# Reordering all engine streams of an embedding tower around a first early chunk

### What is the reference?

```python
e = jnp.stack([tbl_0[ids[:, 0]], ..., tbl_38[ids[:, 38]]], axis=1)
s = jnp.sum(e, axis=-1)
z = s[:, _ROW] * s[:, _COL]          # np.triu_indices(39, k=1)
h = jnp.concatenate([z, dense_ctx], axis=1)
h = jnp.maximum(h @ W_top1 + b_top1, 0.0)    # 757 x 512
h = jnp.maximum(h @ W_top2 + b_top2, 0.0)    # 512 x 256
y = h @ W_top3                               # 256 x 1
```

### What does the change do?

The orders of ScalarE, VectorE and TensorE are rewritten. The front rows (chunk 0) are made before the sums of group 4. The products of the big fields for tiles 0 and 1, which were made for both tiles at once, are made first for tile 0 and later for tile 1, and chunks 1 and 2 of these tiles are turned, copied and multiplied one tile at a time. The late rows of groups 4 and 5 are made earlier, ScalarE's masks 4 to 7 stand ahead of the first gathered sums, and the four semaphores of the rows become one, counted up in order. `fill` calls are added, at the start (10 to 14) and between the first-layer blocks. VectorE's finish of a tile now stands between the steps of tile 3. The amount of arithmetic that is read does not change. The core of the diff, in the order ScalarE, VectorE, TensorE; of TensorE's list the start and all from the first turn on:

```diff
             onehots(0)
             onehots(1)
-            onehots(2)
+            make_onehot(2, 0)
             make_mask(0)
-            onehots(3)
+            make_onehot(2, 1)
             make_mask(1)
+            make_onehot(3, 0)
+            make_mask(2)
+            make_onehot(3, 1)
             copy_sums(0)
-            make_mask(2)
+            make_mask(3)
+            make_onehot(4, 0)
             copy_dense()
-            onehots(4)
+            make_onehot(4, 1)
+            copy_sums(1)
             make_onehot(5, 0)
-            copy_sums(1)
+            make_mask(4)
             make_onehot(5, 1)
+            make_mask(5)
             make_onehot(6, 0)
-            make_mask(3)
+            copy_sums(2)
             make_onehot(6, 1)
-            make_mask(4)
-            copy_sums(2)
             make_onehot(7, 0)
-            make_mask(5)
             copy_sums(3)
             make_mask(6)
+            copy_turned(0, z_t[:, 0, :], B)
+            make_mask(7)
+            copy_turned(1, z_t[:, 1, 0:P], P)
+            copy_sums(4)
+            copy_turned(2, z_t[:, 2, 0:P], P)
             sum_big(1, 0, 1)
-            make_mask(7)
-            copy_turned(0, z_t[:, 0, :], B)
-            sum_big(1, 1, 4)
-            copy_sums(4)
-            copy_turned(1, z_t[:, 1, 0:2 * P], 2 * P)
-            copy_turned(2, z_t[:, 2, 0:2 * P], 2 * P)
             copy_sums(5)
+            sum_big(1, 1, len(STEPS))
             copy_turned(3, z_t[:, 1, 2 * P:B], 2 * P)
-            copy_turned(4, z_t[:, 3, 0:2 * P], 2 * P)
+            copy_turned(4, z_t[:, 1, P:2 * P], P)
+            copy_turned(5, z_t[:, 2, P:2 * P], P)
             copy_sums(6)
-            copy_turned(5, z_t[:, 2, 2 * P:B], 2 * P)
+            copy_turned(6, z_t[:, 3, 0:2 * P], 2 * P)
             copy_sums(7)
-            copy_turned(6, z_t[:, 4, 0:2 * P], 2 * P)
-            copy_turned(7, z_t[:, 5, 0:2 * P], 2 * P)
-            for n in range(0, 2):
-                relu1(0, n, 0, 2 * P)
-            copy_tile(8, 2, 3, 6)
-            for n in range(2, NB1):
-                relu1(0, n, 0, 2 * P)
-            for n in range(NB1):
-                relu1(1, n, 2 * P, 3 * P)
-            copy_tile(9, 3, 3, 5)
-            copy_tile(10, 3, 5, 6)
-            for n in range(NB1):
-                relu1(2, n, 3 * P, 4 * P)
+            copy_turned(7, z_t[:, 4, 0:2 * P], 2 * P)
+            copy_turned(8, z_t[:, 2, 2 * P:B], 2 * P)
+            copy_turned(9, z_t[:, 5, 0:2 * P], 2 * P)
+            relu1(0, 0, 0, 2 * P)
+            relu1(0, 1, 0, 2 * P)
+            copy_tile(10, 2, 3, 6)
+            relu1(0, 2, 0, 2 * P)
+            relu1(0, 3, 0, 2 * P)
+            relu1(1, 0, 2 * P, 3 * P)
+            relu1(1, 1, 2 * P, 3 * P)
+            relu1(1, 2, 2 * P, 3 * P)
+            relu1(1, 3, 2 * P, 3 * P)
+            copy_tile(11, 3, 3, 5)
+            copy_tile(12, 3, 5, 6)
+            relu1(2, 0, 3 * P, 4 * P)
+            relu1(2, 1, 3 * P, 4 * P)
+            relu1(2, 2, 3 * P, 4 * P)
+            relu1(2, 3, 3 * P, 4 * P)
 
         @block.vector
         def _(dve):
...
             ALL, EARLY, LATE = slice(0, TILES), slice(0, 2), slice(2, TILES)
+            WITHIN = {5: (4, 6), 6: (6, 7)}
...
-            def big_early(g):
+            def big_front(t):
+
+                dve.wait_ge(big_summed[t], 1)
+                dve.wait_ge(s_copied, FRONT)
+                outer(slice(t, t + 1), early["big", "front"], NS, NBIG, 0, groups[FRONT][0]).then_inc(pairs_made, 1)
+
+            def bigs_among(t):
+
+                dve.wait_ge(big_summed[t], 1)
+                outer(slice(t, t + 1), early["mid"], NS + FIVE, NBIG - FIVE, NS, FIVE)
+                diagonals(slice(t, t + 1), early, ("fives",), NS, FIVE, 2).then_inc(pairs_made, 1)
+
+            def early_group(g, t0=0, t1=2):
+
                 f0, n = groups[g]
-                return outer(EARLY, early["big", g], NS, NBIG, f0, n)
+                tiles = slice(t0, t1)
+                for t in range(t0, t1):
+                    dve.wait_ge(big_summed[t], 1)
+                cross(tiles, early, g)
+                if g in WITHIN:
+                    within(tiles, early, *WITHIN[g])
+                outer(tiles, early["big", g], NS, NBIG, f0, n).then_inc(pairs_made, 1)
+
+            def late_group(g):
+                i = cross(LATE, late, g)
+                if g in WITHIN:
+                    i = within(LATE, late, *WITHIN[g])
+                i.then_inc(pairs_made, 1)
...
+            def all_steps(t):
+                dve.wait_ge(big_summed[t], 1)
+                for k in range(len(STEPS)):
+                    i = pair_step(t, k)
+                i.then_inc(pairs_made, 1)
+
+            def last_step(k):
+                dve.wait_ge(step_summed, k + 1)
+                pair_step(TILES - 1, k).then_inc(pairs_made, 1)
+
...
+            cut_low(1, 2)
+            split_mid(1)
             mask_picked(0)
             sum_rows(2, 0)
-            cut_low(1, 2)
-            split_mid(1)
             split_low(1)
             sum_rows(2, 1)
             mask_picked(1)
...
+            split_mid(3)
             mask_picked(2)
-            split_mid(3)
-            cross(ALL, early, 1)
             split_low(3)
             sum_big(0)
+            cross(ALL, early, 1)
             mask_picked(3)
             cross(ALL, early, 2)
+            cross(ALL, early, 3)
+            within(ALL, early, 0, FRONT).then_inc(pairs_made, 1)
             sum_rows(4, 0)
-            cross(ALL, early, 3)
-            within(ALL, early, 0, FRONT).then_inc(early_rows, 1)
             sum_rows(4, 1)
             split_mid(4)
+            bigs_among(0)
             split_low(4)
             sum_rows(5, 0)
+            big_front(0)
             mask_picked(4)
             sum_rows(5, 1)
             split_mid(5)
-            dve.wait_ge(big_summed[0], 1)
-            dve.wait_ge(big_summed[1], 1)
-            outer(EARLY, early["big", "front"], NS, NBIG, 0, groups[FRONT][0]).then_inc(early_rows, 1)
+            early_group(4, 0, 1)
             split_low(5)
-            outer(EARLY, early["mid"], NS + FIVE, NBIG - FIVE, NS, FIVE)
-            diagonals(EARLY, early, ("fives",), NS, FIVE, 2)
-            cross(EARLY, early, 4)
-            big_early(4).then_inc(early_rows, 1)
+            late_group(4)
             mask_picked(5)
+            late_group(5)
             sum_rows(6, 0)
-            cross(LATE, late, 4)
+            big_front(1)
             sum_rows(6, 1)
-            cross(LATE, late, 5)
-            within(LATE, late, 4, 6).then_inc(late_rows, 1)
+            bigs_among(1)
             split_mid(6)
-            cross(EARLY, early, 5)
-            within(EARLY, early, 4, 6)
-            big_early(5).then_inc(early_rows, 1)
+            early_group(4, 1, 2)
             split_low(6)
+            early_group(5)
+            mask_picked(6)
             sum_rows(7, 0)
-            mask_picked(6)
             split_mid(7)
             split_low(7)
-            cross(LATE, late, 6)
-            within(LATE, late, 6, 7).then_inc(late_rows, 1)
-            cross(EARLY, early, 6)
-            within(EARLY, early, 6, 7)
-            big_early(6).then_inc(early_rows, 1)
+            early_group(6)
+            late_group(6)
             mask_picked(7)
-            cross(EARLY, early, 7)
-            big_early(7).then_inc(early_rows, 1)
-            cross(LATE, late, 7)
+            late_group(7)
+            early_group(7)
+            split_b2()
             sum_big(2)
-            dve.wait_ge(big_summed[2], 1)
-            for k in range(len(STEPS)):
-                i = pair_step(2, k)
-            i.then_inc(third_rows, 1)
-            split_b2()
-            for k in range(len(STEPS)):
-                sum_step(k)
-                dve.wait_ge(step_summed, k + 1)
-                i = pair_step(TILES - 1, k)
-                if k % 2:
-                    i.then_inc(last_rows, 1)
-            for t in range(TILES):
-                finish(t)
+            all_steps(2)
+            sum_step(0)
+            last_step(0)
+            sum_step(1)
+            last_step(1)
+            finish(0)
+            sum_step(2)
+            last_step(2)
+            finish(1)
+            sum_step(3)
+            last_step(3)
+            finish(2)
+            finish(3)
...
             pe.wait_ge(filler_made, 1)
-            fill(10)
+            fill(14)
             pe.wait_ge(signs_in, 16)
             pe.wait_ge(bits_made, 1)
             spread(0)
             fill(3)
             spread_rows(1, 0)
...
-            pe.wait_ge(early_rows, 1)
+            pe.wait_ge(pairs_made, 1)
             turn(0, [(t, 0) for t in range(TILES)])
             pe.wait_ge(onehot_made, halves(NG))
             fill(3, low[NB1 - 1])
-            layer1_front(0, 1)
+            layer1_front(0, 2)
             pick(4)
-            layer1_front(1, 2)
+            layer1_front(2, 3)
+            pe.wait_ge(pairs_made, 3)
```

(159 more changed lines are left out.)

### What did one profiled run look like?

How to read it: one execution, slowest core, us unless ns; L and a number is a source line. 1 busy time by engine, 2 the same in 40 slices (tenths; PEclk the granted TensorE clock), 3 DMA queues, 4 the chain that set the end, 5 groups by cost and what they waited for, 6 DMA issues and landing times. The chain is left out here.

```text
span 67.5 us, 1038 instructions
## 1 busy us (share of the span) xinstructions
PE 61.5 (91%) x330; PEld 34.2 (51%) x330; DVE 42.1 (62%) x119; ACT 32.2 (48%) x76; POOL 39.5 (59%) x46
## 2 busy tenths in 40 slices
PE   3998799999999999919998989999999999999960
PEld 1322122322233233504327846678888998996930
DVE  1002598899999469990999999838963054321320
ACT  0703999989999765495211212113255642010600
POOL 6078778678688688687687788687688600000000
PEclk9999999999999999999999999999999999999999
DMA  0989999999999999999999992111101010000000
GB/s 0 210 279 349 363 391 420 387 376 389 374 395 398 380 374 385 393 377 374 358 384 375 361 298 60 19 33 35 19 19 39 19 19 0 0 0 0 0 0 1
DMA packets 6762, 14.60 MB, mean 216 GB/s; under 512 B 1891, under 2 KB 2534, under 8 KB 6758
## 3 DMA queue, kind: packets, MB, share of 16 engines
q1 hardware_dynamic: 5046, 13.21, 53.6%
q0 software_dynamic: 1280, 1.31, 7.1%
q10 hardware_dynamic: 432, 0.03, 0.4%
HBM read 14.55 MB, written 0.00 MB: 216 GB/s over the span
## 5 line engine op out<-in xcount | busy, mean ns | idle before, releaser
L257 POOL DMA_INDIRECT rows_b<-in_big_table,idx x40 | 38.4, 959 | 13.6 <-issue 11.9
L656 PE MATMUL bank<-z_t,w_s 128*128 128x256 f32 (+2 forms) x112 | 24.0, 357 | 1.7 <-ACT z_t L303 1.7
L406 DVE TENSOR_REDUCE parts<-table 128x20 f32<-128x1280 f32 (+2 forms) x15 | 20.2, 1347 | 2.6 <-DMA table<-in_small_tables 2.5
L617 PE MATMUL bank<-filler 128*128 128x512 bf16 x63 | 19.4, 421 | 1.1 <-DVE filler L371 1.1
L656 PEld LDWEIGHTS bank<-z_t,w_s 128*128 128x128 f32 x112 | 16.9, 190 | 4.7 <-issue 3.6
L271 ACT ACTIVATE onehot<-bank 128x1024 bf16<-128x1024 f32 (+1 forms) x15 | 14.0, 1015 | 2.8 <-PE bank L601 2.8
L617 PEld LDWEIGHTS bank<-filler 128*128 128x128 bf16 x63 | 5.0, 104 | 8.8 <-issue 6.2
L303 ACT COPY z_t<-bank 128x256 f32<-128x256 f32 (+1 forms) x8 | 3.2, 395 | 9.6 <-PE bank L652 9.6
L710 PE MATMUL bank<-w_s,h 128*128 128x256 f32 x32 | 7.6, 381 | 0.0
L430 DVE TENSOR_TENSOR masked<-bank,col_mask 128x512 bf16<-128x512 f32 (+1 forms) x8 | 5.5, 686 | 3.2 <-PE bank L628 1.6
L443 DVE TENSOR_TENSOR z<-s 128x128 f32<-128x128 f32 (+11 forms) x23 | 6.0, 273 | 1.8 <-ACT s L285 1.6
(11 more groups left out here) (34 smaller groups left out, 30.9 us busy)
## 6 DMA issues: line engine op xcount, KB each, us to landing
table<-in_small_tables SPq DMA_DIRECT2D x9, 640.0 KB, 13.0
w_s<-in_w SPq DMA_DIRECT2D x11, 256.0 KB, 14.3
table<-in_small_tables SPq DMA_DIRECT2D x5, 512.0 KB, 7.5
rows_b<-in_big_table,idx POOLq DMA_INDIRECT x40, 5.5
w_s<-in_w SPq DMA_DIRECT2D x1, 512.0 KB
ids_s<-in_ids_rep SPq DMA_DIRECT2D x3, 128.0 KB, 6.7
table<-in_small_tables SPq DMA_DIRECT2D x1, 320.0 KB, 16.8
tail<-in_tail_rows SPq DMA_DIRECT2D x1, 256.0 KB, 12.3
```

What stands on the lines that cost most here:

```text
L257: nc.gpsimd.indirect_dma_start(rows_b[:, t, f, :], None, big_tables[f], bass.IndirectOffsetOnAxis(ap=idx[:, i:i + 1], axis=0)).then_inc(ga ...
L406: nc.vector.tensor_reduce(parts[:, f:f + n, 0:c], src, AX.X, ALU.add).then_inc(rows_summed, 1)
L617: nc.tensor.matmul(into[:, :], filler[:, :], filler[:, :].unsqueeze(1).broadcast_to([P, B // P, P]), start=True, stop=True)
L656: w = nc.tensor.matmul(low[n][:, a:b], w1_s[:, slot(c, is_late), n * P:(n + 1) * P], z_t[:, c, a:b], start=c == 0, stop=last, skip_group_c ...
```

### What were the times without the change?

| | |
|---|---|
| time, median of three | 68.93 us |
| profiled execution, its own time | 69.45 us |
| its span in the trace | 67.5 us |
| TensorE busy | 61.5 us (91%) |
| VectorE busy | 42.1 us (62%) |
| ScalarE busy | 32.2 us (48%) |
| GpSimd busy | 39.5 us (59%) |
| fillers on TensorE | 63 instructions, 19.4 us |
| granted TensorE clock, mean of the span | 0.999 |

### What was expected?

TensorE's unbroken tail sets the end, VectorE its start. Waits 4.5 less 2.2 remaining, 1.4 for tile-wise products and 0.1 for narrow matmuls give 0.8 us; less 0.3 for fillers, 0.5 us gained: 68.4 us, range 67.2 to 69.6.

### Faster or slower?

Run time went up by 3.2%.

The changed kernel took 71.09 us (median of four executions, 70.72 to 71.63) against 68.98 us before: 1.032 times the time, 95% interval 1.029 to 1.036. It is slower by 2.1 us. Single executions of a kernel can come out longer as a whole; the ratios in this text leave those out, the medians count all. The profiled execution took 71.27 us, with a span of 69.4 us (before: 69.45 and 67.5).

The account below looks back on a forecast made before the run.

Parts of the forecast that it names:

- 4.5 us of waits become 2.2: VectorE's waits before the masks of groups 3 and 4 and the last group's rows: 4.5 us, 2.2 us left.
- The fillers: Four more at TensorE's start make ScalarE's one-hots 0.5 to 1.3 us later; 0.3 us reaches the end.
- The tile-wise products: Working tile by tile costs VectorE about seven more small products of 0.2 us each, 1.4 us.
- TensorE's tail: From the turn of the last early chunk at 47.28 us, some 18 us of products that no reordering shortens.
- The first products: Expected some 1.5 us sooner, with front rows ahead of group 4's sums and ScalarE freed from a gather.
- VectorE's finishes between the steps of tile 3: Late interleaving with tile 3's rows on VectorE should fit behind TensorE's products; no cost was entered.
- The counter-case: Late one-hots keep group 4's mask in place; tile-wise work adds 1.4 us less 0.7 of waits: 69.6 us; slower 0.31.

### Why was the prediction wrong?

The prediction was 68.4 us, faster; measured were 71.09 us, outside its range of 67.2 to 69.6.

**The main cause.** Two things were lost, each about as large as the 1.8 us by which the new front alone puts the mask of group 4 sooner in the trace, so that gain pays for one of them only. First, seven fillers ahead of and between the first spreads (14 instead of 10 at the start, 3 instead of 2 in three places) delay everything behind them: without them the changed kernel took 69.41 us instead of 71.09, so they are 1.7 of the 2.1 us. Second, behind the mask of group 4, VectorE's step just behind the new front, the new order lets VectorE and TensorE wait for each other. With the old front and only the new order behind it the kernel still took 70.20 us against 69.05 before; with the new front and the old order behind, 68.97. From that mask to VectorE's last product it is 33.7 to 33.8 us with the old order and 35.4 to 35.5 us with the new, whether the mask comes late or 2 us sooner: 1.6 us. From this mask to that of group 7 VectorE is busy 11.39 us before and 11.48 after, but idle 0.49 and 2.38 us. The new list uses a group's sums straight behind its mask and puts picks and adding up behind dense products on TensorE. Moving group 5's pick, split, adding up and copy ahead of those products, and ScalarE's sums of tile 1 into its idle time, shortened this by 0.62 us in the trace; where the last 1.0 us lies is open.

**The step that failed: "4.5 us of waits become 2.2".** I took three old waits of VectorE away (ahead of the masks of groups 3 and 4 and of the last group's rows) and guessed what would remain. The three did shrink, from 4.5 to 1.7 us, but new ones of 3.0 us came beside them, so from group 3's mask on VectorE waits 4.7 us in all, as before (4.8). I had named the places (picks and adding up behind products that wait for VectorE) and gave them too small a price. An old wait is no loss that a new order refunds; the list has to have other work ready in its place.

**The fillers were mis-sized, by 1.4 us.** I let 0.3 us of them reach the end, and looked at the four at the start only. The first spread did come 0.9 us later, within my 0.5 to 1.3. But all of this delay went on, and the three others came on top: VectorE waited 2.45 us ahead of the masks of groups 0 to 2, where it had not waited before, and without the seven fillers 0.22 us. With them taken out the times fell by 1.7 us, and in the traces both the mask of group 4 and the end came 2.06 us sooner, part of it by the scatter of the start. It reached the end because the change also freed ScalarE's first copy from tile 1's gather. With the old order behind, taking the same fillers out moved the end of VectorE's work by 0.02 us: there ScalarE waited 2.29 us for the gather instead. (That kernel's time still rose, from 68.97 to 69.79 us, which stays unexplained.) Without the fillers the new front puts the mask of group 4 at 30.11 us, 1.8 us sooner than before, part of it again by the start, and the loss behind it uses that up: that kernel took about the time of the one before (ratio 1.007, 1.000 to 1.013). No kernel here was clearly faster than the one before. The six fillers between the first-layer blocks had no term in my sum; without them the stretch behind the mask was 0.44 us shorter, while the time stayed at 71.12 us.

**The tile-wise products were priced too high.** I took 1.4 us of VectorE for them; all of VectorE's work grew by 0.7 us. They do not explain the longer stretch, in which VectorE is busier by 0.1 us only, though 0.87 us of tile 0's products had moved in front of it. With the measured sizes the sum is 0.1 us gained by waits, 0.7 lost by products and 1.7 by fillers: 2.3 us slower, where 2.1 were measured. That the terms simply add up is an estimate.

**TensorE's tail was not fixed.** I said that from the turn of the last early chunk some 18 us of products remain that no order shortens. It ran unbroken in both kernels, 17.9 us from 47.28 us before and 17.1 us from 50.02 us after: four products of chunk 4 now stand ahead of that turn. So it began 2.7 us later and ended 1.9 us later.

**What held.** The end is set by when this tail starts, and VectorE sets when it starts: TensorE's last wait ended with the mask of group 7 at 46.72 us. The first products came sooner, by 1.0 us and not 1.5. VectorE's finishes between the steps of tile 3 cost nothing: tile 3's last turn at 62.00 us follows the products ahead of it without a gap. The counter-case named the late one-hots rightly and gave 69.6 us; it had none of the new waits in it, and the kernel was 1.5 us slower still.

### What carries over to other kernels?

When two engines with fixed lists hand results to and fro, put enough of the consumer's other work between the step that sends and the step that needs the answer: here the bare trip VectorE, TensorE, ScalarE, VectorE is 0.55 us, and 3 us of other work used to stand in it. A filler was free here while something else held the chain (0.02 us behind a wait for a gather) and cost 1.7 us where the same change had removed that hold; before adding one, look at what holds the step behind it. Judge a reorder by the idle time of the engine that paces it over a whole stretch: here a wait that one move took away came back at the next exchange, and the old waits came back as new ones of the same sum.

### What did the runs show of the hardware?

TensorE's fillers at the start, 512 columns each, came every 0.43 us at first (the pace of its lower level, 1.2 GHz) and every 0.22 us later (that of 2.4 GHz), though the granted clock reads 1.00 in these rows. When the pace rose differed between executions: ten fillers took 3.82 to 4.45 us in four profiled executions, fourteen 4.58 to 6.14 us in seven. With fourteen, the first spread waits for them, so this scatter of 1.6 us goes into the start of the work: the first spread came between 5.57 and 7.13 us. The Trainium skill, page "TensorE: Matmul & The Clock Gate", Part 1, says that the number of slow products at a kernel's start differs from run to run; these traces agree, with the 3.82 to 4.45 us for the same ten fillers.

The time from the issue of the output's 2 KB write to the end of the span was 1.8 us in most profiled executions, but 3.0, 3.2, 3.4 and 3.4 us in four; nothing in the kernels' last instructions differs, and the cause is open.
